# Residuals added by matmul, a transposed second product, and a row sum in the normalisation of a two-layer attention kernel

## The diff under test

Six things change. (1) The last group's two heads go to two banks; ScalarE copies one, VectorE the other. (2) The second attention's residual is added into the output bank by a product with the identity; moments and normalisation then read the bank, and ScalarE copies it to `x`. (3) The second feed-forward product is computed transposed into two banks, on top of the transposed residual; the scale of the grouped query moves from there to the weights. (4) The last residual and its bias are added by products with the identity. (5) In ten groups the scaling of the probabilities also writes a row sum that nothing reads. (6) In the second attention ScalarE splits weights after the turned copy, and the grouped keys' product stands ahead of the turn.

```diff
@@ -91,6 +91,8 @@
 
 
 LATE_SPLITS = [11, 12]
+
+BESIDE_POOL = (1, 2, 3, 4, 5, 6, 7, 9, 11, 12)
 WARM = 8
 
 
...
@@ -477,16 +481,14 @@
 
             pool.wait_ge(gw_in, 16)
             for kc in range(KC):
-                pool.tensor_copy(W4[:, kc, :, :, :], gq_w[:, kc, :].rearrange("p (k o c) -> p k o c", k=KVH, o=1)
-                                 .to_broadcast([P, KVH, REP, GR * HD])).then_inc(w4_ready, 1)
+                pool.tensor_scalar(W4[:, kc, :, :, :], gq_w[:, kc, :].rearrange("p (k o c) -> p k o c", k=KVH, o=1)
+                                   .to_broadcast([P, KVH, REP, GR * HD]), HD ** -0.5, None,
+                                   ALU.mult).then_inc(w4_ready, 1)
             grouped_values()
             deviation(2)
             pool.wait_ge(xn_ready, KC * 3)
             residual(2, R_B2)
-            for k in range(4):
-                key_blocks(k)
-            residual(3, R_L1BO)
-            for k in range(4, KVH):
+            for k in range(KVH):
                 key_blocks(k)
 
             pool.wait_ge(rest_sum, 1)
...
@@ -561,8 +563,7 @@
                     act.wait_ge(wo_done, G - 1)
                 for h in range(HG):
 
-                    out = Of[:, h, :] if G == LAST else Oh[G % 2][:, h, :]
-                    ins = act.activation(out, Ob[:, h * Q:(h + 1) * Q], ACT.Identity,
+                    ins = act.activation(Oh[G % 2][:, h, :], Ob[:, h * Q:(h + 1) * Q], ACT.Identity,
                                          bias=col(layer, C_LV + g * HG + h))
                 ins.then_inc(o_hi, 1)
 
...
@@ -622,11 +623,15 @@
                     turned_out(G)
                     output_weights_hi(G)
                     value_weights_hi(3)
-                for J in early_splits(G):
-                    weights_hi(J)
+                if G < NG:
+                    for J in early_splits(G):
+                        weights_hi(J)
                 if G:
                     turned_out(G)
-                if G % NG == NG - 1:
+                if G >= NG:
+                    for J in early_splits(G):
+                        weights_hi(J)
+                if G == NG - 1:
                     output_hi(G)
                 if G == NG - 1:
                     weights_hi(LATE_SPLITS[0])
...
@@ -636,9 +641,15 @@
                     weights_hi(LATE_SPLITS[1])
                     key_hi(11)
                     query_hi(NG)
+
+            act.wait_ge(pv_first, 1)
+            act.activation(Of[:, 0, :], Ob[:, 0:Q], ACT.Identity, bias=col(1, C_LV + H - HG)).then_inc(o_hi, 1)
             for n in range(KVH // 2):
                 grouped_keys_out(n)
             h_turned(2, C_MLP, C_MLP + KC)
+
+            act.wait_ge(xn_ready, KC * 3)
+            act.activation(x, Wb[:, 0:D], ACT.Copy).then_inc(x_new, 1)
             for f in range(FC):
                 act.wait_ge(hid_done, f // 4 + 1)
                 act.activation(gel[:, f, :], (Kb, Vb)[f // 4][:, :, :].rearrange("p a b -> p (a b)")
...
@@ -647,8 +658,8 @@
 
             act.activation(table_use[:, :], ident[:, 0:1], ACT.Exp).then_inc(table_used, 1)
 
-            act.wait_ge(xT_done, 1)
-            act.activation(hT[:, 0, :], Qb[:, 0:Q], ACT.Copy, scale=HD ** -0.5).then_inc(xT_out, 1)
+            act.wait_ge(fc2_done, 1)
+            act.activation(hT[:, 0, :], Qb[:, 0:Q], ACT.Copy).then_inc(xT_out, 1)
 
             act.wait_ge(bq_scaled, 1)
 
...
@@ -712,7 +723,11 @@
                 dve.reciprocal(rsum[:, :], sums[:, :]).then_inc(rsum_done, 1)
                 dve.wait_ge(rsum_done, G + 1)
                 for h in range(HG):
-                    ins = dve.tensor_scalar(prob[:, h, 0:S], prob[:, h, 0:S], rsum[:, h:h + 1], None, ALU.mult)
+                    p, r = prob[:, h, 0:S], rsum[:, h:h + 1]
+                    if G in BESIDE_POOL:
+                        ins = dve.tensor_scalar(p, p, r, 0.0, ALU.mult, ALU.add, accum_out=row_sum[:, h:h + 1])
+                    else:
+                        ins = dve.tensor_scalar(p, p, r, None, ALU.mult)
                 ins.then_inc(normed, 1)
 
             def key_lo(J):
...
@@ -744,19 +759,19 @@
                 dve.tensor_tensor(wol[G % SPLIT_QO][:, :], wo[G % RAW_QO],
                                   woh[G % SPLIT_QO][:, :].bitcast(F32), ALU.subtract).then_inc(wo_lo, 1)
 
-            def moments(n):
-                dve.bn_stats(stats[:, :], x[:, :]).then_inc(ln_step, 1)
+            def moments(n, src=x):
+                dve.bn_stats(stats[:, :], src).then_inc(ln_step, 1)
                 dve.wait_ge(ln_step, 2 * n + 1)
                 dve.bn_aggr(mv[:, :], stats[:, :]).then_inc(ln_step, 1)
                 dve.wait_ge(ln_step, 2 * n + 2)
                 dve.tensor_scalar(rstd[:, :], mv[:, 1:2], L1_EPS if n == 3 else LN_EPS, None,
                                   ALU.add).then_inc(var_ready, 1)
 
-            def normal(n):
+            def normal(n, src=x):
                 dve.wait_ge(rstd_ready, n + 1)
                 for kc in range(KC):
                     c = slice(kc * P, (kc + 1) * P)
-                    dve.tensor_scalar(xn[:, c], x[:, c], mv[:, 0:1], rstd[:, :], ALU.subtract,
+                    dve.tensor_scalar(xn[:, c], src[:, c], mv[:, 0:1], rstd[:, :], ALU.subtract,
                                       ALU.mult).then_inc(xn_ready, 1)
 
             def h_turned_half(n, scale, offset):
...
@@ -825,14 +840,22 @@
                     n = G // NG + 1
                     if G < LAST:
                         output_lo(G)
+                    else:
+
+                        dve.wait_ge(pv_done, G + 1)
+                        dve.tensor_scalar(Of[:, 1, :], Qb[:, 0:Q], col(1, C_LV + H - 1), None, ALU.add).then_inc(o_lo, 1)
                     for kind, J in before:
                         (key_lo if kind == "K" else value_out)(J)
                     dve.wait_ge(wo_done, G + 1)
-                    add_residual(n, Wb[:, 0:D])
-                    moments(n)
+                    rows_new = x
+                    if G < LAST:
+                        add_residual(n, Wb[:, 0:D])
+                    else:
+                        rows_new = Wb[:, 0:D]
+                    moments(n, rows_new)
                     for kind, J in late[:1]:
                         (key_lo if kind == "K" else value_out)(J)
-                    normal(n)
+                    normal(n, rows_new)
                     for kind, J in late[1:]:
                         (key_lo if kind == "K" else value_out)(J)
                     if G == NG - 1:
...
@@ -845,10 +868,8 @@
                     query_lo(NG)
                     for kind, J in last:
                         (key_lo if kind == "K" else value_out)(J)
-            dve.wait_ge(fc2_done, 1)
-            add_residual(3, Wb[:, 0:D])
-            dve.wait_ge(xT_done, 1)
-            dve.tensor_scalar(hT[:, 1, :], Ob[:, 0:Q], HD ** -0.5, None, ALU.mult).then_inc(xT_out1, 1)
+            dve.wait_ge(fc2_done, 2)
+            dve.tensor_copy(hT[:, 1, :], Ob[:, 0:Q]).then_inc(xT_out1, 1)
 
             def grouped_query_lo(k):
 
...
@@ -927,10 +948,9 @@
             scales_out(1)
             grouped_scaled(1)
             dve.wait_ge(last_done, 1)
-            add_residual(4, Ob[:, D:2 * D])
-            moments(3)
+            moments(3, Ob[:, D:2 * D])
             dve.wait_ge(var_ready, 4)
-            dve.scalar_tensor_tensor(out=y, in0=x[:, :], scalar=mv[:, 0:1], in1=rows[:, R_GAMMA:R_GAMMA + D],
+            dve.scalar_tensor_tensor(out=y, in0=Ob[:, D:2 * D], scalar=mv[:, 0:1], in1=rows[:, R_GAMMA:R_GAMMA + D],
                                      op0=ALU.subtract, op1=ALU.mult).then_inc(centered, 1)
             dve.wait_ge(centered, 1)
             dve.wait_ge(rstd_ready, 4)
...
@@ -1032,18 +1052,26 @@
 
                 if G >= 1:
                     pe.wait_ge(o_lo, G)
+                if G == LAST:
+                    pe.wait_ge(q_lo, GROUPS)
                 for h in range(HG):
+                    out = Qb[:, 0:Q] if G == LAST and h else Ob[:, h * Q:(h + 1) * Q]
                     for t in range(TC):
-                        ins = pe.matmul(Ob[:, h * Q:(h + 1) * Q], values[:, G % RING, t, h * K:(h + 1) * K],
+                        ins = pe.matmul(out, values[:, G % RING, t, h * K:(h + 1) * K],
                                         PT[G % 2][:, h, t, :], start=(t == 0), stop=(t == TC - 1))
+                    if G == LAST and h == 0:
+                        ins.then_inc(pv_first, 1)
                 ins.then_inc(pv_done, 1)
 
             def output(G):
                 g, i = G % NG, G % SPLIT_QO
                 if G == LAST:
+
+                    pe.wait_ge(xb_ready, 2)
+                    pe.matmul(Wb[:, 0:D], ident, xb[:, :], start=False, stop=False)
                     pe.wait_ge(wo_in[G % RAW_QO], (G // RAW_QO + 1) * 16)
-                    pe.wait_ge(o_hi, G + 1)
                     for h in range(HG):
+                        pe.wait_ge((o_hi, o_lo)[h], G + 1)
```

(41 more changed lines are left out.)

## The computation

```python
# layer 0, for i in (1, 2)
h = layer_norm(x, ln_i)
x = x + cross_attention(h, ctx, ...) @ wo_i + bo_i      # keys and values have one learned row more
h = layer_norm(x, ln_mlp)
x = x + gelu(h @ w_fc1 + b_fc1) @ w_fc2 + b_fc2         # 256 -> 1024 -> 256
# layer 1
q = x @ Wq + bq; k = ctx @ Wk + bk; v = ctx @ Wv + bv   # 32 / 8 / 8 heads of 8
scores = q . k / sqrt(8) + mask
x = softmax(scores) @ v @ Wo + bo + x
out = (x - mean(x)) * rsqrt(var(x) + eps) * gamma + beta
```

## Baseline

| what | before |
|---|---|
| median of 3 runs | 167.78 us (167.35 to 168.15) |
| the profiled execution: its time, the span of its slowest core | 166.99 us, 165.2 us |
| busy TensorE, VectorE, ScalarE, GpSimd | 149.6, 110.1, 105.2, 78.0 us |
| mean granted TensorE clock, cores | 0.988 to 0.997 |
| second attention ends, feed-forward ends | about 122.6 us, 133.3 us |
| busy TensorE of 0:40, 40:80, 80:120, 120:140, 140:166 | 36.9, 39.0, 38.4, 17.1, 18.3 us |

### One profiled run, no edit

One profiled execution on the slowest core, in us unless ns is written; L12 is line 12 of the kernel. 1 busy time (PEld: TensorE's weight loads), 2 busy tenths in 40 slices (PEclk: granted clock), 3 DMA queues, 4 the chain that ended last, 5 costly groups with the idle time before them and its releaser, 6 DMA issues.

```text
span 165.2 us, 3558 instructions; the slowest of 8 cores (162.1 to 165.2 us)
## 1 busy us (share of the span) xinstructions
PE 149.6 (91%) x1220; PEld 135.2 (82%) x1220; DVE 110.1 (67%) x309; ACT 105.2 (64%) x289; POOL 78.0 (47%) x81
## 2 busy tenths in 40 slices
PE   6879998999999999999889999999978979799960
PEld 5659998999999988999879998999957958565730
DVE  0277877977979776756667877787522028998843
ACT  3245987686595686353593896567537836999910
POOL 1055555172471858937079269600007989800001
PEclk9999999999999999999999999999999999999998
DMA  5799999999575399401995143086000000000000
GB/s 155 183 327 284 324 316 319 319 342 285 192 286 197 124 308 252 173 0 54 280 364 175 61 127 127 0 300 274 4 0 4 0 0 2 0 6 0 4 0 32
DMA packets 9090, 25.61 MB, mean 155 GB/s; under 512 B 1136, under 2 KB 1520, under 8 KB 8816
## 3 DMA queue, kind: packets, MB, share of 16 engines
q1 hardware_dynamic: 9072, 25.38, 47.7%
HBM read 25.25 MB, written 0.13 MB: 154 GB/s over the span
## 4 chain that ended last, share of the span: by engine, by line
PE 49%; ACT 16%; DMA 15%; DVE 10%; issue 4%; SPq 3%; POOL 1%; POOLq 1%; ACTq 0%; DVEq 0%
DMA wkv_ring<-wkv_dram 9%; ACT wqo_ring L667 7%; DMA wqo_ring<-wq_dram 6%; PE Ob L1037 6%; PE Qb L1003 4%; DVE prob L715 4%; PE PTb L1026 3%; PE Kb L945 3%; PE Vb L945 3%; PE Vb L947 3%; PE Kb L947 3%; PE Kb L946 3%; PE Vb L946 3%; ACT prob L574 2%; PE Wb L1155 2%
## 5 line engine op out<-in xcount | busy, mean ns | idle before, releaser
L383 POOL TENSOR_TENSOR wkvl<-wkv_ring,wkvh 128x1024 fp32r<-128x1024 f32 (+1 forms) x15 | 33.1, 2207 | 39.9 <-ACT wkvh L536 33.7
L574 ACT ACTIVATE prob<-Sb,nmax 128x257 f32<-128x257 f32 x32 | 14.9, 472 | 12.3 <-DVE nmax L707 12.3
L515 ACT ACTIVATE keys_hi<-Kb 128x512 fp32r<-128x512 f32 x16 | 9.6, 599 | 16.0 <-PE Kb L947 12.8
L715 DVE TENSOR_SCALAR prob<-prob,rsum 128x256 f32<-128x256 f32 x32 | 18.2, 608 | 0.6
L1037 PE MATMUL Ob<-PT,values 128*128 128x128 f32 x128 | 17.3, 278 | 1.1 <-ACT PT L582 1.1
L945 PE MATMUL Vb<-wkvh,cTl 128*128 128x256 f32 x60 | 17.9, 299 | 0.0
L1003 PE MATMUL Qb<-hT,wqo_ring 128*128 128x128 f32 x128 | 17.0, 276 | 0.9 <-DMA wqo_ring<-wq_dram 0.5
L945 PE MATMUL Kb<-cTh,wkvl 128*128 128x256 f32 x60 | 17.4, 290 | 0.1
L404 POOL TENSOR_TENSOR rstd<-rstd,minus_half 128x1 f32<-128x1 f32 x4 | 3.0, 744 | 29.6 <-DVE rstd L752 29.6
L946 PE MATMUL Kb<-cTl,wkvh 128*128 128x256 f32 x60 | 16.9, 281 | 0.0
L947 PE MATMUL Kb<-cTh,wkvh 128*128 128x256 f32 x60 | 16.8, 280 | 0.0
(11 more groups left out here) (168 smaller groups left out, 432.0 us busy)
## 6 DMA issues: line engine op xcount, KB each, us to landing
wkv_ring<-wkv_dram SPq DMA_DIRECT2D x12, 768.0 KB, 7.6
wqo_ring<-wq_dram SPq DMA_DIRECT2D x16, 256.0 KB, 7.1
wqo_ring<-wo_dram SPq DMA_DIRECT2D x16, 256.0 KB, 5.7
wkv_ring<-w_dram SPq DMA_DIRECT2D x2, 1024.0 KB, 9.1
wkv_ring<-wkv_dram SPq DMA_DIRECT2D x7, 256.0 KB, 8.4
wkv_ring<-wkv_dram SPq DMA_DIRECT2D x2, 512.0 KB, 8.2
rows<-rows_dram SPq DMA_DIRECT2D x1, 832.0 KB, 10.1
gw<-gw_dram SPq DMA_DIRECT2D x1, 640.0 KB, 5.9
```

Of the source, the lines that this page charges most:

```text
L383: pool.tensor_tensor(wkvl[i][:, part], wkv[J % RAW_KV][:, part], wkvh[i][:, part].bitcast(F32), ALU.subtract).then_inc(wkv_lo, 1)
L574: act.activation(prob[:, h, :], Sb[h][:, 0:T1], ACT.Exp, bias=nmax[:, h:h + 1], accum_out=sums[:, h:h + 1]).then_inc(exp_done, 1)
L715: ins = dve.tensor_scalar(prob[:, h, 0:S], prob[:, h, 0:S], rsum[:, h:h + 1], None, ALU.mult)
```

## Expected

TensorE was taken as nearly always busy up to 120 us, then feed-forward products, ScalarE's exponentials and TensorE again. Terms: 0.6 + 0.4 + 0.4 + 0.25 - 0.45 + 0.3 = 1.5 us, so 166.3 us, range 165.0 to 167.8.

## Measured

Run time went down by 2.8%.

The changed kernel takes 163.48 us (median of 4, 163.13 to 163.81) against 167.85 us: 0.9716 of the time before, 95% interval 0.9677 to 0.9755. It is 4.4 us faster, where 1.5 us were forecast. The profiled execution took 163.81 us, so the two traces hold 3.2 us of it. All times here are of executions in which no group of four cores ran at a lowered clock; one execution of the kernel before that was measured beside the last two experiments (181.49 us) is left out for that.

The account below looks back on a forecast made before the run.

Parts of the forecast that it names:

- the gain of the scaling: Scaling of probabilities in ten groups: steadier with a row sum, about 0.45 us each; 0.6 of 1.4 us taken back.
- The orders: ScalarE's turned copy ahead of the weight split takes back 0.4 of the 1.1 us TensorE waits for it.
- Feed-forward: Second product to copy: 1.0 us goes, product 3.8 us against 3.5, residual turns add 0.45; gain 0.25 us.
- the adding and turning: Feed-forward, between the second product's end (133.32) and the copy (134.30): 1.0 us that goes.
- Last group: Two engines copy one head each, residual product inside TensorE's 0.81 us wait; output about 0.4 us earlier, gain 0.4.
- End: TensorE gets 0.9 us more where it has no room, one addition of 0.42 us goes; loss 0.45 us.
- Exponentials: GpSimd loses one addition and the wait before it, which may give 0.3 us in the exponentials.

Follow-up runs that it names:

- the last two experiments: Kernel before with row sum and both orders: 165.06 us against 167.5, ratio 0.9848; with row sum and only ScalarE's order: 165.1 us, ratio 0.9855.

## Review

### Why the forecast had the right sign and a third of the size

**The main cause.** VectorE's scaling of the probabilities was held up by GpSimd's work beside it, and the form of it that also writes a row sum is not. With this form alone the kernel took 164.99 us against 167.1, 2.1 us less and the largest effect of any single part. The pair of instructions for a group's two heads needs 0.62 us in its old form with nothing beside it, 1.2 to 1.7 us in most groups in which GpSimd splits weights, and 0.9 us in every group in the new form. What held it was not the split alone. Of the 139 stretched scalings of the kernel before, on all cores, 55 ended just after a weight split, 70 just after the value row that GpSimd makes next, and 14 after other instructions of GpSimd. The largest gain came in group 12, where GpSimd's copy of the grouped query's weights held the second head; here the kernel before, and then the one with the row sum alone, core 3:

```profile
101.28 0.72 POOL L375 TENSOR_TENSOR vrow<-wkv_ring 128x256 f32<-128x256 f32 x1
101.64 1.57 DVE L715 TENSOR_SCALAR prob<-prob,rsum 128x256 f32<-128x256 f32 x2
101.96 2.14 POOL L480 COPY W<-gw 128x1024 f32<-128x1024 f32 x2
```

```profile
98.55 0.48 DVE L720 TENSOR_SCALAR_CACHE_REDUCE prob<-prob,rsum 128x256 f32<-128x256 f32 x1
98.86 2.02 POOL L483 COPY W<-gw 128x1024 f32<-128x1024 f32 x2
98.95 0.48 DVE L720 TENSOR_SCALAR_CACHE_REDUCE prob<-prob,rsum 128x256 f32<-128x256 f32 x1
```

A step is the time from ScalarE's copy of one group's turned (transposed) probabilities to that of the next group. In groups 3 to 6 the pair went from 1.6 to 0.9 us without any effect (6.5 us a step both ways), because TensorE had other work: it was busy for all of 30 to 50 us. With the row sum alone the steps to group 7 and group 12 became shorter by 0.37 and 0.77 us, that to group 13 by 0.18, and those to groups 8 and 9 together by 0.17.

The Trainium skill bears on this, in the page "SBUF — State Buffer", section "Who interferes with whom": VectorE and GpSimd share one pair of ports as an exclusive lock, a tensor-scalar operation may take it, and the form that also writes out its accumulator does not. The traces agree: in the kernel before the old form took 343 to 358 ns with no GpSimd instruction beside it and up to 1129 ns with one, and each stretched one ended 0.14 to 0.16 us after a GpSimd instruction; the new form took 475 to 482 ns either way.

**The step that failed: the gain of the scaling.** The forecast gave the new form 0.45 us for each head, which was right (0.89 us for two). It then capped the gain by 1.4 us, the time that the rows of TensorE's matmuls show as waits for the probabilities, and took 0.6 us of it. With the row sum alone the nine steps from group 6 to group 15 became 1.5 us shorter (58.74 to 57.20), more than the cap. The rows of the matmuls hide part of each wait. Each matmul is recorded for 0.28 us, though the next one starts 0.12 us after it, so a wait shows there only from 0.28 us on; in group 12 on core 3 of the kernel before, the last product starts at 102.65 and the first of the turn at 103.26, 0.49 us late, and the row has 0.33 us:

```profile
102.65 0.28 PE L947 MATMUL Kb<-cTh,wkvh 128*128 128x256 f32 x1
103.26 0.33 PE L1026 MATMUL PTb<-small,prob 128*128 128x128 f32 x1 [0.33 <-DVE prob L715]
```

By the starts, TensorE lost 2.4 us to such waits from group 6 on, and 0.9 us with the row sum alone: 1.5 us less, as much as the nine steps. The rows of the weight loads, which say 2.7 us before and 1.2 us then, give the same difference. So the matmul rows were the wrong cap, and taking less than half of it understated the gain a second time. The term was 0.6 us; by the traces it was 1.5 us, by the times 2.1 us.

**The orders: gain 0.4 forecast, and wrong alone.** In the second attention ScalarE was to make the turned copy before it splits weights, and TensorE the grouped keys' product before the turn. The reason was right as far as it went. In the kernel before ScalarE makes group 8's turned copy behind a weight split that waits for its load, here on core 3 of the kernel before:

```profile
82.48 1.06 ACT L536 ACTIVATE wkvh<-wkv_ring 128x1024 fp32r<-128x1024 f32 x1 [2.16 <-DMA wkv_ring<-wkv_dram]
83.45 0.58 ACT L582 ACTIVATE PT<-PTb 128x512 f32<-128x512 f32 x1
```

The step to group 8 took 17.8 to 20.1 us by core, and 17.3 us on all with the new order. But with the orders alone the whole was 1.4 us slower (168.5 against 167.1), since the later split meets the scaling of groups 9 and 11: on core 3 a pair took 2.18 and 1.57 us there, and 1.71 and 1.16 us before. With the row sum in place the scaling no longer stretches, and groups 7 to 9 keep a gain (22.4 us, against 23.4 before and 23.3 with the row sum alone); 0.5 us of it is lost again in groups 12 to 15. So the parts don't add: 1.4 us slower and 2.1 us faster alone, 2.4 us faster together (165.06 against 167.5). The forecast weighed each part by itself.

**Feed-forward: 0.25 forecast, 0.6 measured.** From the first gelu to the copy of the result it is 6.20 us before and 5.58 after, the same on every core. The term for the adding and turning was right at 1.0, and ScalarE even starts 0.2 us before the last product ends, since its bank is finished earlier. The two products that bring in the residual took the 0.45 us forecast. The second product was mis-sized: sixteen of 128 columns take 3.7 us (127.19 to 130.93) against 3.6 us for eight of 256, so 0.1 us more and not 0.3; the forecast had put 3.5 for the latter, though its own row said 3.62.

**Last group: 0.4 forecast, 0.6 measured**, from the turned copy to the first copy of grouped keys (4.19 to 3.58 us on every core). The product of the residual with the identity started at 118.18, before VectorE's copy of the second head (118.38).

**End: a loss of 0.45 forecast, 0.24 measured.** The added products were to cost 0.9 us, and the addition that goes was to give back 0.42. With the products left out, the stretch from the last turned copy to the end took 42.82 us against 43.75, so they cost 0.93 us. From the start of the last output product the rest gained 0.69 us, not 0.42 us (3.92 to 3.24): beside the addition, GpSimd's power (the inverse square root of the variance) went from 0.78 to 0.55 us on every core. These are the kernel before and the changed one:

```profile
161.70 0.78 POOL L404 TENSOR_TENSOR rstd<-rstd,minus_half 128x1 f32<-128x1 f32 x1 [4.67 <-DVE rstd L752]
```

```profile
158.75 0.55 POOL L408 TENSOR_TENSOR rstd<-rstd,minus_half 128x1 f32<-128x1 f32 x1 [5.13 <-DVE rstd L767]
```

VectorE's operation beside it now reads one of its inputs from PSUM; before, both came from SBUF. The same section of the Trainium skill's page "SBUF — State Buffer" says that a VectorE instruction with two SBUF inputs contends with a GpSimd instruction that reads SBUF; the two durations agree with it, and so does the same power on core 3 of the kernel before at 123.97, where VectorE stood idle: 0.55 us. But not every case in these traces follows that rule: in the changed kernel VectorE's subtraction of two SBUF tiles took its usual 0.68 us beside GpSimd's scaled copy, which reads SBUF too. That the input from PSUM is the reason is argued from the traces, not tried alone.

**Exponentials: 0.3 forecast, nothing.** From the copy of the feed-forward result to the last exponential it is 22.09 us before and 22.25 after. The page of the kernel before has these 32 exponentials with 0.0 us of idle time before them, so nothing that GpSimd gave back could have shown there; why they took 0.16 us more was not followed.

**What stays open.** The last group, the feed-forward part and the end, without orders and row sum, took 166.74 us, 0.9972 (0.9944 to 1.0) of the time before. The whole change has 0.9716, row sum and orders without the rest 0.9848, some 2.2 us apart. The traces account for 1.2 us of that: 0.86 behind group 15, and 0.4 at group 13, where GpSimd's longer scaled copy stands beside a VectorE subtraction of 0.68 us and the plain copy beside one of 1.19 us. The rest lies within the intervals and was not followed. Nor do the traces hold the whole gain: of the 4.4 us between the medians they show 3.1 us on the mean core.

### What to carry to other kernels

Where the same VectorE instruction takes three times as long in some places (0.35 and 1.12 us here), look whether it ends just after a GpSimd instruction each time; if so, look for a form that isn't held, and try it even if it is slower undisturbed. Cap the gain of a faster producer by how late TensorE's next product starts, not by the idle time in the rows of its matmuls, which overlap. An order that moves one engine's work may move another's onto it, so test it together with what removes the collision.

### What the runs showed of the hardware

- VectorE's scaling of 128x256 with a row sum took 475 to 482 ns with and without a GpSimd instruction beside it. Without the row sum it took about 350 ns alone and up to 1452 ns beside GpSimd, and each of the 139 stretched ones of the kernel before ended 0.14 to 0.16 us after a GpSimd instruction had ended.
- GpSimd's plain copy of 128x1024 took 1.04 to 1.10 us and the same copy with a constant factor 2.8 to 3.3 us. Both held VectorE's old scaling (a head took 1.12 us in group 12 beside the first, a pair 1.65 us in group 13 beside the second). VectorE's subtraction of two SBUF tiles was stretched by the plain copy (1.19 us) and not by the slower one (0.68 us).
- Matmuls of 256 columns started 0.12 us apart and were recorded for 0.28 us each, so the rows of matmuls showed 0.33 us of a wait that delayed the next start by 0.49 us.
- A product of 256 columns split into two of 128 with other weights cost almost nothing more: 3.7 us for sixteen, 3.6 us for eight.
